# Expert weights split before they are turned, and turned by transposing transfers

## What was changed

The weights of an expert are split into halves as they lie, and each half is turned by one transposing transfer into one of three buffers. The splits of experts 0 and 1 move into the shared network, those of expert e + 2 into the units of expert e. The third product alternates between two pairs of PSUM banks. The last unit's product is not summed by GpSimd: it and the sum of the rest are turned apart and added in PSUM-sized pairs. The bias of the cross attention's output is added in four parts by GpSimd in the last batch of the audio stage, and the first split of the output stage is cut in two.

```diff
@@ cross_attention, GpSimd
                 if p in MAX_AT:
                     shift(b, MAX_AT.index(p))
+                if not left and 3 <= p < 3 + late.BIAS_PARTS:
+                    late.pool(pool, x, p - 3)
...
@@ OutputWeights
+    BIAS_PARTS = 4
+
+    def pool(self, pool, x, i):
+        if i == 0:
+            pool.wait_ge(self.loaded, 48)
+        n = TT // self.BIAS_PARTS
+        at = x[:, i * n:(i + 1) * n, :]
+        pool.tensor_tensor(at, at, self.bo.unsqueeze(1).broadcast_to([P, n, D]), ALU.add).then_inc(self.xb_ready, 1)
...
@@ cross_output
+    PART = PAIRS // 2
+    O_PARTS = [(slice(0, PART), slice(0, P)), (slice(PART, PAIRS), slice(0, P))] + \
+              [(slice(0, PAIRS), slice(t * P, (t + 1) * P)) for t in range(1, TT)]
...
@@ experts
-    we = [[m.sb(f"expert_{s}{i}", [P, 3, KD, HID], F16) for s in "hl"] for i in range(2)]
+    wn = [m.sb(f"expert_{s}", [P, 3, KD, HID], F16) for s in "hl"]
+    we = [[m.sb(f"expert_T{s}{i}", [P, 12, P], F16) for s in "hl"] for i in range(3)]
...
+    def y_bank(u):
+        return 4 + 2 * (u % 2)
...
@@ experts, SyncE
+        def turn_expert(e):
+            sp.wait_ge(we_lo, 3 * (e + 1))
+            if e >= 3:
+                sp.wait_ge(y_ready, 2 * (e - 3) + 2)
+            for to, src in zip(we[e % 3], wn):
+                sp.dma_start_transpose(to[:, :, :], src[:, :, :, :].rearrange("p n c d -> p (n c d)")).then_inc(we_turned[e % 3], 16)
+
+        for e in range(2):
+            turn_expert(e)
+            weights.load_expert(sp, a, e + 2)
         sp.wait_ge(gT_out, 1)
...
         for e in range(2, E):
-            sp.wait_ge(we_lo, 3 * (e - 1))
-            weights.load_expert(sp, a, e)
+            turn_expert(e)
+            if e + 2 < E:
+                weights.load_expert(sp, a, e + 2)
...
@@ experts, TensorE
-        pe.wait_ge(gT_out, 1)
-        pe.wait_ge(mT_out, 1)
         pe.wait_ge(su_out, 2 * KS)
...
+        first_two(0, 0, 0)
+        pe.wait_ge(gT_out, 1)
+        pe.wait_ge(mT_out, 1)
...
-            if not (last and parity == 1):
...
-                turn_weights(e + 1, 1 - parity, (0, 1) if half == 0 else (2,))
             if not very_last:
-                ne, nhalf, nparity = next_of(e, half, parity)
...
+                ne, nhalf, _ = next_of(e, half, parity)
+                first_two(u + 1, ne, nhalf)
+            if very_last:
+                pe.wait_ge(ta_ready, NU)
+                pe.wait_ge(acc_ready, NU - 1)
+                turn_out(acc[:, :, HALF:T], 0, range(KD))[-1].then_inc(acc_turned, 1)
+            last_one(u, e, half)
...
+        pe.wait_ge(yt_ready, NU)
+        pe.wait_ge(y_last, 1)
+        turn_out(tb[1], 4, (0,))
+        pe.wait_ge(y_last, 2)
+        for mm in turn_out(tb[1], 4, (1,))[1::2]:
+            mm.then_inc(y_turned, 1)
+        pe.wait_ge(tb_ready, NU)
+        pe.wait_ge(acc_ready, NU)
+        for mm in turn_out(acc[:, :, 0:HALF], 2, range(KD))[1::2]:
+            mm.then_inc(acc_turned, 1)
...
@@ experts, ScalarE
+        def weights_hi(e, n):
+            if n == 0:
+                act.wait_ge(wf_loaded[e % 2], 48 * (e // 2 + 1))
+                if e:
+                    act.wait_ge(we_turned[(e - 1) % 3], 32 * ((e - 1) // 3 + 1))
+            split_hi(act, wn[0][:, n, :, :], wf[e % 2][:, n, :, :], SW).then_inc(we_hi, 1)
...
                 split_hi(act, sh[0][:, j, :], sg[:, j, :], SA).then_inc(sh_hi, 1)
+                if j < 3:
+                    weights_hi(n, j)
...
-            if not (last and parity == 1):
-                weights_hi(e + 1, 1 - parity, (0, 1) if half == 0 else (2,))
+            if e + 2 < E:
+                for n in ((0, 1) if half == 0 else (2,)):
+                    weights_hi(e + 2, n)
             if not very_last:
                 hidden(u + 1, *next_of(e, half, parity))
...
@@ experts, VectorE
+        def weights_lo(e, n):
+            dve.wait_ge(we_hi, e * 3 + (n + 1))
+            split_lo(dve, wn[1][:, n, :, :], wf[e % 2][:, n, :, :], wn[0][:, n, :, :], SW).then_inc(we_lo, 1)
...
         for t in range(TT):
-            dve.wait_ge(fin_ready, t + 1)
-            dve.tensor_tensor(xn[:, t, :], bank[:, t, 0:D], x[:, t, :], ALU.add).then_inc(fin_added, 1)
+        dve.wait_ge(fin_added, 1)
+        for i in range(2):
+            dve.wait_ge(y_turned, i + 1)
+            dve.tensor_tensor(xn[:, 4 + 2 * i:6 + 2 * i, :], by_tile(4 + i), xn[:, 4 + 2 * i:6 + 2 * i, :], ALU.add).then_inc(fin_added, 1)
+        for i in range(2):
+            dve.wait_ge(acc_turned, i + 2)
+            dve.tensor_tensor(xn[:, 2 * i:2 * i + 2, :], by_tile(2 + i), x[:, 2 * i:2 * i + 2, :], ALU.add).then_inc(fin_added, 1)
```

More of the change, by code:

```diff
@@ L616, in _, with cross_attention @@
         dve.tensor_scalar(gains[:, 1:2], gains[:, 1:2], 1.0, 1 / SA, ALU.add, ALU.mult)
-def cross_attention(nc, m, a, scr, OT, audio, rel, queries, context, front, late, ident):
+def cross_attention(nc, m, a, scr, OT, x, audio, rel, queries, context, front, late, ident):
     NPREP = NCH // 2
@@ L1278, in load @@
         sp.dma_start(self.bo, a["bo"].rearrange("(o n) -> o n", o=1).broadcast_to([P, D])).then_inc(self.loaded, 16)
-    def pool(self, pool, x):
-        pool.tensor_tensor(x[:, :, :], x[:, :, :], self.bo.unsqueeze(1).broadcast_to([P, TT, D]), ALU.add).then_inc(self.xb_ready, 1)
+    BIAS_PARTS = 4
[5 more added lines that the diff above has]
+        pool.tensor_tensor(at, at, self.bo.unsqueeze(1).broadcast_to([P, n, D]), ALU.add).then_inc(self.xb_ready, 1)
     def scalar(self, act, i):
@@ L1301, in cross_output @@
     block = m.ctx.enter_context(nc.Block())
-    EIGHTH = T // 8
+    PART = PAIRS // 2
+    O_PARTS = [(slice(0, PART), slice(0, P)), (slice(PART, PAIRS), slice(0, P))] + \
+              [(slice(0, PAIRS), slice(t * P, (t + 1) * P)) for t in range(1, TT)]
     @block.gpsimd
     def _(pool):
-        weights.pool(pool, x)
         norm.pool(pool)
@@ L1310, in _ @@
     def _(act):
-        for h in range(8):
-            c = slice(h * EIGHTH, (h + 1) * EIGHTH)
-            split_hi(act, O[0][:, :, c], OT[:, :, c], SA).then_inc(o_hi, 1)
+        for k, c in O_PARTS:
+            split_hi(act, O[0][:, k, c], OT[:, k, c], SA).then_inc(o_hi, 1)
     @block.vector
     def _(dve):
-        for h in range(8):
-            c = slice(h * EIGHTH, (h + 1) * EIGHTH)
+        for h, (k, c) in enumerate(O_PARTS):
             dve.wait_ge(o_hi, h + 1)
-            split_lo(dve, O[1][:, :, c], OT[:, :, c], O[0][:, :, c], SA).then_inc(o_lo, 1)
-        dve.wait_ge(weights.xb_ready, 1)
+            split_lo(dve, O[1][:, k, c], OT[:, k, c], O[0][:, k, c], SA).then_inc(o_lo, 1)
+        dve.wait_ge(weights.xb_ready, weights.BIAS_PARTS)
         for t in range(TT):
@@ L1332, in _ @@
         for t in range(TT):
-            pe.wait_ge(o_lo, t + 1)
+            if t:
+                pe.wait_ge(o_lo, t + 2)
             for k in range(PAIRS):
+                if t == 0 and k in (0, PART):
+                    pe.wait_ge(o_lo, k // PART + 1)
                 mm = mm3(pe, bank[:, t, 0:D], [o[:, k, t * P:(t + 1) * P] for o in O], [w[:, k, :] for w in weights.wo],
@@ L1699, in experts @@
     bias = m.sb("bias", [P, 3, E, KH])
-    b1_now = [m.sb(f"b1_now{i}", [P, KH]) for i in range(2)]
     before = m.sb("before", [P, E, E])
@@ L1734, in experts @@
     sh_hi, sh_lo, sz_ready, sz_out = m.sem("shared_h_hi"), m.sem("shared_h_lo"), m.sem("sz_ready"), m.sem("sz_out")
-    b1_ready = m.sem("b1_now_ready")
-    we_turned, we_hi, we_lo = m.sem("expert_turned"), m.sem("expert_w_hi"), m.sem("expert_w_lo")
+    we_hi, we_lo = m.sem("expert_w_hi"), m.sem("expert_w_lo")
+    we_turned = [m.sem(f"expert_turned{i}") for i in range(3)]
     a_ready, ta_ready, h_ready, h_hi, h_lo = m.sem("a_ready"), m.sem("ta_ready"), m.sem("h_ready"), m.sem("h_hi"), m.sem("h_lo")
@@ L1740, in experts @@
     yt_ready, acc_ready = m.sem("yt_ready"), m.sem("acc_ready")
-    fin_ready, fin_added, stored = m.sem("fin_ready"), m.sem("fin_added"), m.sem("out_stored")
+    y_last, acc_turned, y_turned = m.sem("last_y_ready"), m.sem("acc_turned"), m.sem("last_y_turned")
+    fin_added, stored = m.sem("fin_added"), m.sem("out_stored")
     block = m.ctx.enter_context(nc.Block())
     GROUPS = (slice(0, 1), slice(1, 2), slice(2, E))
+    OUT_ORDER = (4, 6, 0, 2)
+    by_tile = lambda at: bank[:, at, :].rearrange("p (t d) -> p t d", t=2)
+    def y_bank(u):
+        return 4 + 2 * (u % 2)
     def units(eng, body):
@@ L1770, in _ @@
         for e in range(2, E):
-            sp.wait_ge(we_lo, 3 * (e - 1))
-            weights.load_expert(sp, a, e)
[L1773 to L1776, removed]
+            turn_expert(e)
+            if e + 2 < E:
+                weights.load_expert(sp, a, e + 2)
+        for n, t in enumerate(OUT_ORDER):
+            sp.wait_ge(fin_added, n + 2)
+            sp.dma_start(out.rearrange("(t b) q d -> (b q) t d", b=2)[:, t:t + 2, :], xn[:, t:t + 2, :]).then_inc(stored, 16)
+        sp.wait_ge(stored, 16 * len(OUT_ORDER))
```

(86 more changed lines are left out.)

## The program it belongs to

```python
out = out.reshape(b, nq, INNER)
return out @ Wo + bo                                   # end of the cross attention, added to x
...
logits = xt @ gate_w.T
scores = jax.nn.softmax(logits.astype(jnp.float32), axis=-1)
top_vals, idx = jax.lax.top_k(scores, K)               # K = 2 of E = 8
weights = jnp.take_along_axis(scores, idx, axis=1).astype(x.dtype) * ROUTE_SCALE
xs = xt[:, None, :] * weights[:, :, None]
for e in range(E):
    mask = (idx == e).astype(x.dtype)
    h = jax.nn.silu(jnp.einsum('tkd,hd->tkh', xs, w1[e]) + b1[e])
    x2 = jnp.einsum('tkh,dh->tkd', h, w2[e]) + b2[e]
    x3 = jnp.einsum('tkd,hd->tkh', xs, w3[e]) + b3[e]
    y = y + jnp.sum(x2 * x3 * mask[:, :, None], axis=1)
z = jax.nn.silu(xt @ sw1.T) * (xt @ sw2.T) @ sw3.T
return (y + z).reshape(B, S, D)                        # added to x
```

## Baseline

| what | value |
|---|---|
| time, median of 3 runs | 1635.87 us (1634.98 to 1638.24) |
| time of the profiled execution, and its span | 1643.0 us, 1641.2 us |
| TensorE busy | 1559.7 us, 95% |
| VectorE busy | 1030.3 us, 63% |
| ScalarE busy | 814.4 us, 50% |
| GpSimd busy | 689.3 us, 42% |
| mean granted TensorE clock | 0.982 |

### Its profile

How to read it: one execution, slowest core, us unless ns; L and a number is a source line. 1 busy time by engine, 2 the same in 40 slices (tenths; PEclk the granted TensorE clock), 3 DMA queues, 4 the chain that set the end, 5 groups by cost and what they waited for, 6 DMA issues and landing times. The chain is left out here.

```text
span 1641.2 us, 32851 instructions
## 1 busy us (share of the span) xinstructions
PE 1559.7 (95%) x13037; PEld 1107.6 (67%) x13037; DVE 1030.3 (63%) x2369; ACT 814.4 (50%) x1372; POOL 689.3 (42%) x614
## 2 busy tenths in 40 slices
PE   6988999999999999999999999999999978988997
PEld 3645777777777777777777777777777664654443
DVE  5554656566665656566665656566665666865886
ACT  6654555555555555555555554555544422443332
POOL 3406535454444535354544535354544515410222
PEclk9999999999999999999999999999999989999998
DMA  7996978787788979798787889797896703004110
GB/s 194 280 263 154 164 152 189 137 181 152 154 163 156 169 143 189 134 184 152 150 159 152 172 151 193 134 184 140 161 163 142 136 2 92 2 1 193 39 39 26
DMA packets 570008, 235.54 MB, mean 144 GB/s; under 512 B 516419, under 2 KB 555535, under 8 KB 567553
## 3 DMA queue, kind: packets, MB, share of 16 engines
q1 hardware_dynamic: 569857, 233.46, 68.7%
HBM read 74.92 MB, written 32.62 MB: 66 GB/s over the span
## 5 line engine op out<-in xcount | busy, mean ns | idle before, releaser
L854 POOL TENSOR_TENSOR prob_l<-prob,prob_h 128x768 f16<-128x768 f32 (+1 forms) x256 | 408.9, 1618 | 619.2 <-ACT prob_h L1064 619.2
L1132 DVE TENSOR_REDUCE maxes<-S 128x1 f32<-128x512 f32 (+1 forms) x384 | 261.7, 682 | 196.6 <-PE S L54 196.0
L1056 ACT ACTIVATE prob<-S,negmax 128x1508 f32<-128x1508 f32 x128 | 194.2, 1517 | 297.6 <-DVE negmax L1137 297.6
L52 PE MATMUL U_bank<-front,probT_h 128*128 128x256 f16 (+1 forms) x768 | 209.4, 273 | 0.1
L52 PE MATMUL U_bank<-ctx_h,probT_h 128*128 128x256 f16 (+1 forms) x768 | 209.5, 273 | 0.0
L54 PE MATMUL U_bank<-ctx_h,probT_l 128*128 128x256 f16 (+1 forms) x768 | 209.3, 273 | 0.0
L54 PE MATMUL U_bank<-front,probT_l 128*128 128x256 f16 (+1 forms) x768 | 209.2, 272 | 0.0
L53 PE MATMUL U_bank<-ctx_l,probT_h 128*128 128x256 f16 (+1 forms) x768 | 209.2, 272 | 0.0
L53 PE MATMUL U_bank<-front,probT_h 128*128 128x256 f16 (+1 forms) x768 | 209.2, 272 | 0.0
L1064 ACT ACTIVATE prob_h<-prob 128x768 f16<-128x768 f32 (+1 forms) x256 | 198.6, 830 | 0.3
L52 PE MATMUL S<-front 128*128 128x512 f16 (+2 forms) x512 | 161.2, 324 | 7.3 <-ACT prob L1056 5.7
(11 more groups left out here) (362 smaller groups left out, 3773.9 us busy)
## 6 DMA issues: line engine op xcount, KB each, us to landing
ctx_nat<-in_ctx SPq DMA_DIRECT2D x16, 1408.0 KB
skew_score_scratch<-rel_ext SPq DMA_DIRECT2D x32, 280.0 KB, 3.8
OT<-in_w SPq DMA_DIRECT2D x24, 256.0 KB, 3.8
kt_scratch<-KT SPq DMA_DIRECT2D x4, 1488.0 KB, 16.5
KT_b<-kt_scratch SPq DMA_DIRECT2D x16, 372.0 KB, 3.4
V_b<-v_scratch SPq DMA_DIRECT2D x16, 308.0 KB
rel_q<-skew_score_scratch SPq DMA_DIRECT2D x64, 77.0 KB, 2.6
skew_prob_scratch<-tprob SPq DMA_DIRECT2D x32, 154.0 KB, 2.5
```

The costliest lines, as they stand in the source:

```text
L52: pe.matmul(out, lh, rh, start=first, stop=False)
L854: pool.tensor_tensor(lo[:, c], prob[:, c], hi[:, c], ALU.subtract).then_inc(psplit_lo, 1)
L1056: act.activation(prob[:, :], S[:, :, :].rearrange("p n f -> p (n f)")[:, 0:AUD], ACT.Exp, bias=negmax[:, 0:1], scale=1 / (SA * SA), accum_ ...
L1132: dve.tensor_reduce(maxes[:, n:n + 1], S[:, n, 0:width(n)], X, ALU.max).then_inc(maxes_ready, 1)
```

## Measured

Change in run time: -0.64%.

The changed kernel took 1626.4 us (median of 9 runs, 1621.32 to 1631.27) beside 1638.24 us of the kernel before on the same chip (9 runs, 1633.59 to 1639.56): a ratio of 0.9936, 95% interval 0.9924 to 0.9947, that is about 10.5 us less (the two medians lie 11.8 us apart; the text goes by the ratio). It lies inside the predicted range, 6 us above the predicted time.

What follows compares the result with a forecast made beforehand. The prediction took TensorE to bound the loop over experts. Loop 8.3 us, less 1.5 of waits, plus 3 at the start, 5 at the end and 1 in the output stage made 16 us: 1620 us, range 1613 to 1628.

Steps and rivals of the forecast that it cites:

- Loop: In the loop over experts: 76 transposes taken out remove 8.3 us, less 1.5 us allowed for waits.
- The term of the transposes: In the loop over experts: taking out 76 transposes of 0.109 us each removes 8.3 us from TensorE.
- the cycle of VectorE's chain and GpSimd's sum: In the expert loop: tb, x3, lo, y (5.1 us) and a 2.36 us sum take about 7.7 us, products 7.78.
- Waits for the turning transfers: In the expert loop: waits on turning transfers, one behind the broadcast of the gates, cost 1.5 us.
- an expert's turn of 12 us: In the expert loop: turning takes 12 us instead of 4 to 5, ScalarE's split waits, time near 1640 us; slower 0.04.
- Output stage: At the output stage's start: the first split of 1.56 us is halved, saving 1 us.
- the moved bias add: The output bias add, moved to the audio stage, fits into idle GpSimd time: 0 us.
- Start: At the first expert: product follows the gates' transposes, eviction awaits their broadcast; first last product at 1502, not 1505.2: 3 us.
- End: After the last unit: no 2.72 us wait, last sum and half the final transposes off the path, adds paired: 5 us.

## Looking back

### Why the prediction was right in its direction and range, and where its sum was off

The change gained 0.64% (ratio 0.9936, 0.9924 to 0.9947; about 10.5 us): by the traces about 4 us at the start of the output stage, 2.2 us at the start of the experts, 2.5 us in their loop and 2.8 us at the end. The main cause that it was not the 16 us forecast: the turned weights' split now reads two operands in SBUF and keeps GpSimd from its sum, so that the loop over experts is set by VectorE and GpSimd. An expert took 16.85 us before and 16.71 us after, although TensorE was relieved of 1.3 us. Two runs show it. With three `tb` buffers, so that nothing waits for the sum, an expert took 15.54 us and the kernel 1624.33 us (ratio 0.9884, 0.9862 to 0.9905). With VectorE's low split of the weights left out of the loop (experts 2 to 7 then use an older low half) the sums fell from 2.75 and 3.34 us to 2.36 us, and an expert took 15.54 us as well.

- **Loop: forecast 6.8 us (8.3 of transposes less 1.5 of waits), got 2.5 us** (117.27 to 114.80 us from the first last product to the last eviction). The term of the transposes held: with three `tb` buffers the loop gained 8.3 us (117.27 to 108.98). The step that failed is the cycle of VectorE's chain and GpSimd's sum "of about 7.7 us against 7.78 us" of products. It took the sum at 2.36 us from the kernel before, where the weight split read PSUM and one SBUF operand. The change moved that operand to SBUF, and the sum became 3.34 and 2.75 us, the units 8.66 and 8.05; only the last three units, with nothing left to split, had sums of 2.36 us and took 7.7, and they gave 1.6 of the 2.5 us. That this is the operand and not the transfers is shown by the kernel before with only that operand exchanged: sums of 3.34 and 2.73 us, with no turning transfer in the loop. The Trainium skill, page "SBUF — State Buffer", section "Who interferes with whom", says that a VectorE instruction with two SBUF inputs contends with a GpSimd instruction that reads SBUF, and that whichever issues first blocks the other. The trace agrees, nearly to the full length: a sum that started 0.16 us into one split of 0.68 us was 0.39 us longer, one that started 0.16 us into two of 1.28 us together was 0.98 us longer.
- **Waits for the turning transfers: allowed 1.5 us, cost nothing.** ScalarE waited 8.3 us for them in all, and still 8.2 us in the run with three `tb` buffers, whose units past the first were all 7.77 us, TensorE's own pace. The way in which the forecast saw the time turn slower, an expert's turn of 12 us, did not come: where ScalarE waited, it went on 4.9 to 5.9 us after the first of an expert's two transfers was issued.
- **Output stage: forecast 1 us, gave about 4 us.** The forecast took the first split at 1.56 us, the mean of eight, halved it, and priced the moved bias add at 0, as work for idle GpSimd time. The mean hid that in the kernel before the first split alone took 4.51 us and the other seven about 1.14 each: beside GpSimd's 4.5 us add, in its old place, VectorE's first split could not run. With the add alone put back, the first half split took 4.40 us instead of 0.7, the stage's first matmul came 5.13 us after ScalarE's first split instead of 1.41, and the kernel took 3.3 us more (ratio 0.9956, 0.9942 to 0.997, whose interval overlaps that of the changed kernel by 0.0005). It is the rule of the loop the other way round, with GpSimd first. The rest of the 5.2 us by which this stretch shrank is not explained by the change: the kernel before took 123.51 to 127.61 us for it in two profiles that differ only behind it.
- **Start: forecast 3 us, got 2.2 us.** As forecast, the first eviction had to wait for the broadcast of the gates, 6.24 us from its issue. TensorE stood idle for 5.01 us, and its next eight matmuls started about 0.43 us apart instead of 0.216, at the granted clock's lower level, 1.2 GHz (granted clock 0.50 from 1487.1 to 1490.0 us); at the higher level these eight would have been about 1.5 us shorter. The kernel before had eleven such matmuls at this place (granted clock 0.50 from 1491.8 to 1496.0 us).
- **End: forecast 5 us, got 2.8 us.** The last product no longer waits for the previous unit's sum directly, but it waited 2.75 us for the unit's `hT_l`, which came late behind a `tb` that waited for a sum, and most of it ran at the lower clock (granted clock 0.50 from 1613.1 to 1616.0 us), from 1612.43 to 1616.92 us. TensorE had idled 0.72 and 2.75 us around eight transposes. In the run with three `tb` buffers the idle time was 0.44 us, the same product took from 1610.00 to 1612.80, and the end stretch took 14.27 instead of 15.94 us, a gain of 4.5 us over the kernel before.

Two of the errors (loop and end, 6.5 us too much) and the underrated output stage (3 us too little) partly cancel: 16 - 4.3 - 2.2 - 0.8 + 3 is 11.7 us, near the measured 10.5. So the direction was right by its mechanism, and the range was met in part by luck: the 3 us that were missing from the forecast of the output stage are not what it argued.

### What to carry to other kernels

When an operand moves from PSUM to SBUF, look for what GpSimd does beside it: in this kernel a split of VectorE that reads two SBUF operands and a sum or add of GpSimd took turns, and the later one's duration in the old profile (2.36 us) no longer held. Idle time of GpSimd is therefore not enough to call work on it free: the same add cost 3.7 us at the start of the output stage, and nothing that these profiles could separate in the audio stage, whose end scattered by 8.4 us. Look at the first instruction of a group by itself, too: a mean of 1.56 us held one of 4.51. And before time is taken off the busiest engine, close every cycle that lies within a few per cent of it (here a third buffer) in the same change, or the gain stays in the new wait.

### What was not expected of the hardware

- A 0.68 us split stretched GpSimd's 2.36 us sum to 2.75 us, two of them to 3.34 us, in four kernels alike; left out, 2.36 us came back.
- GpSimd's 4.5 us add held up a half split of VectorE that began 0.66 us after it for its whole remaining length; the profile shows this as a split of 4.40 us, not as a wait. The matmul behind the split started 0.6 us after the add had ended.
- TensorE's granted clock fell to its lower level 0.7 us into the last product after idle times of 0.72 and 2.75 us, and did not after 0.44 us; the twelve matmuls' product then took 4.5 instead of 2.8 us. The idle time alone does not tell when: after one wait of 2.72 us the kernel before kept the higher level through its last product, and with only the split's operand exchanged a wait of 2.73 us was followed by the lower level (granted clock 0.50) from the seventh matmul on. No run here separates the reason.
